# Attention and mixture of experts on eight cores: eight shared-expert groups ahead of the expert tiles and 24 behind them, expert choice in two parts, one-hots made by three engines

**Profiler page.** The page is one execution under the profiler, slowest core; times in us unless marked ns, Lnnn a source line. Parts: engine busy times, 40 slices in busy tenths (PEclk is TensorE's granted clock), DMA queues, the critical chain, the costliest instruction groups (busy, mean ns, idle before and its releaser), DMA issues.

```text
span 1588.4 us, 25400 instructions; the slowest of 8 cores (1554.3 to 1588.4 us)
## 1 busy us (share of the span) xinstructions
PE 1376.6 (87%) x8207; PEld 689.1 (43%) x8207; DVE 721.0 (45%) x1254; ACT 693.7 (44%) x1084; POOL 382.8 (24%) x419
## 2 busy tenths in 40 slices
PE   2788989899999999999989669999898999997373
PEld 2344444454544544545434324445454555543121
DVE  6465545364546445656558112222222222326657
ACT  6676766574646534555652113333332333320000
POOL 1000000000000011100014324444444445527431
PEclk9899999999999999999999889999999999998887
DMA  9665768699999999984309996865867485749997
GB/s 230 173 133 127 140 134 142 146 145 157 128 135 158 117 112 181 189 187 133 119 36 133 222 283 206 287 196 178 300 201 279 138 298 144 275 136 319 323 336 263
DMA packets 90238, 299.32 MB, mean 188 GB/s; under 512 B 25920, under 2 KB 30272, under 8 KB 79360
## 3 DMA queue, kind: packets, MB, share of 16 engines
q0 software_dynamic: 55408, 176.15, 54.3%
q1 hardware_dynamic: 34704, 121.56, 23.1%
HBM read 483.89 MB, written 116.92 MB: 378 GB/s over the span
## 4 chain that ended last, share of the span: by engine, by line
PE 61%; DMA 22%; DVE 6%; issue 5%; ACT 4%; POOL 1%; DVEq 0%; ACTq 0%; SPq 0%; another core or an unknown queue 0%; POOLq 0%
PE PS_PV L903 13%; PE PS_SE L1280 7%; PE PS_SO L1280 7%; PE PS_PV L1297 7%; PE PS_SO L877 6%; PE PS_SE L877 4%; DMA out<-OVB 4%; DMA OVB<-wup_d,WIDX 4%; PE PS_T L826 3%; PE PS_SE L920 3%; DMA ACC<-qk_img 3%; DMA x_d<-ACC 3%; DMA KV<-wdn_d,WIDX 2%; PE PS_SE L853 2%; DMA PTS<-xrow_d,TOKI 2%
## 5 line engine op out<-in xcount | busy, mean ns | idle before, releaser
L903 PE MATMUL PS_PV<-KV,PTS 128*128 128x512 bf16 x608 | 137.8, 379 | 0.0
L1349 ACT COPY PBF<-PS_T 128x1024 bf16<-128x1024 bf16 x79 | 80.0, 1012 | 128.0 <-PE PS_T L1254 128.0
L655 DVE SCALAR_TENSOR_TENSOR ACC<-ACC,SM,PS_PV 128x1024 f32<-128x1024 f32 x56 | 71.7, 1281 | 113.1 <-PE PS_PV L903 113.1
L1397 DVE COPY Q<-PS_PV 128x512 f32<-128x512 f32 x79 | 54.7, 692 | 143.8 <-PE PS_PV L1297 122.7
L538 POOL DMA_DIRECT2D wup_d<-w_img x32 | 16.8, 524 | 426.0 <-PE PS_SO L877 324.8
L781 ACT COPY PTS<-PS_T 128x1024 bf16<-128x1024 bf16 (+1 forms) x88 | 85.6, 972 | 75.4 <-PE PS_T L890 75.4
L903 PE MATMUL PS_PV<-VP,PTS 128*128 128x512 bf16 x480 | 108.8, 379 | 0.0
L1297 PE MATMUL PS_PV<-KV,STG 128*128 128x512 bf16 x424 | 101.2, 382 | 4.9 <-DMA KV<-wdn_d,WIDX 3.1
L877 PE MATMUL PS_SO<-KV,Q 128*128 128x512 bf16 x432 | 100.1, 385 | 0.0
L1383 DVE TENSOR_TENSOR STG<-STG,PS_SE 128x512 bf16<-128x512 f32 x40 | 27.5, 688 | 147.2 <-PE PS_SE L1280 146.9
L1355 ACT ACTIVATE STG<-PS_SO 128x512 f32<-128x512 f32 x47 | 28.1, 597 | 145.8 <-PE PS_SO L1321 85.7
(11 more groups left out here) (220 smaller groups left out, 2719.0 us busy)
## 6 DMA issues: line engine op xcount, KB each, us to landing
y_d<-Q SPq DMA_DIRECT2D x79, 512.0 KB
wup_d<-w_img POOLq DMA_DIRECT2D x32, 1024.0 KB, 28.1
STG<-x_seq SPq DMA_DIRECT2D x36, 512.0 KB, 13.1
wdn_d<-w_img POOLq DMA_DIRECT2D x16, 1024.0 KB, 28.2
ACC<-x_seq SPq DMA_DIRECT2D x28, 512.0 KB, 13.1
ACC<-x_own SPq DMA_DIRECT2D x19, 512.0 KB, 8.4
x_d<-ACC SPq DMA_DIRECT2D x16, 512.0 KB, 6.6
OVB<-x_d SPq DMA_DIRECT2D x16, 512.0 KB, 8.3
```

Source lines behind the costliest of these rows:

```text
L655: v.scalar_tensor_tensor(acc(m), acc(m), smc(C_ALPHA + N_RS[i] % 3), PS_PV[:, :], ALU.mult, ALU.add).then_inc(s_acc, 1)
L903: op = t.matmul(PS_PV[:, half * 512:(half + 1) * 512], src[:, kt * 128:(kt + 1) * 128], vslice(p, kt, half * 512, 512), start=(kt == 0), s ...
L1349: s.copy(lane2(XT, q, D), PXT).then_inc(s_xte, 1)
L1397: v.tensor_copy(lane2(YS, q, D)[:, 512:1024], PS_PV[:, 512:1024]).then_inc(s_yev, 1)
```

**Timings so far.**

- time, median of 3 runs (range): 1597.09 us (1591.96 to 1603.52)
- the profiled execution's own time: 1590.17 us
- its span on the slowest core, core 5 (spans of the 8 cores): 1588.4 us (1554.3 to 1588.4)
- busy: TensorE, VectorE, ScalarE, GpSimd: 87%, 45%, 44%, 24%
- core 5: last attention scores done, first shared group starts: 754.2 us
- core 5: last router logits reduced by VectorE: 821.1 us
- core 5: MSEL copied, the choice of experts over: 838.9 us
- core 5: one-hots begun, token matmuls done: about 858 us, 882.5 us
- core 5: first tile's up matmuls start: 906.7 us
- core 5: last tile's down matmuls done: 1420.8 us
- TensorE busy in 880 to 960 us of core 5: 53.0 of 80 us
- TensorE busy in 1400 to 1590 us of core 5: 116.6 of 190 us

**Computes.**

```python
# per layer; x is (2, 8192, 1024) float32
x = x + attention(layernorm(x))                # causal, one head, width 1024
xt = layernorm(x)
scores = softmax(xt @ gate_w.T)                # 16 experts in 4 groups
# best 2 groups by their maximum, then the best 4 experts inside them
weights, indices = top_k(masked(scores), 4)
y = sum_k weights[k] * (silu(xt @ w1[e]) * (xt @ w3[e])) @ w2[e]   # INTER = 512
z = (silu(xt @ ws1) * (xt @ ws3)) @ ws2                            # shared, 1024 wide
x = x + y + z
```

**Patch.** Eight of the 32 shared groups, and outputs for four of the 16 slots, stay ahead of the tiles; 24 groups and 12 outputs stand in the tail, there mixed one by one with the additions of expert rows. The six drain steps behind the attention hold no shared groups. Experts are chosen in two parts, 12 slots during the drain and four behind it. The one-hot of a pair's tile is made by VectorE, its product with the row number by ScalarE and with the slot number by GpSimd, in four pieces; the row one-hot is made in two. TOKI is made before the weight index WIDX, and the gathers of tile rows 0 and 1 wait for TOKI alone. The conversion of weights runs at one piece per attention step for the first 20 steps, and is over eight steps behind step 56. The slots are combined in plain order.

```diff
-NEARLY = 16
-NDRAIN = 6
+NEARLY = 8
 NSH = 32
+NFIRST = 12
...
-    for s in range(NSLOT + NDRAIN):
+    for s in range(NSLOT + 6):
         extra = []
         for kind, lag in (("norm2", 5), ("xh", 6), ("xl", 6), ("fin", 2), ("ft", 3), ("ov", 4),
                           ("gate", 6), ("ln2", 4), ("split", 5)):
             if 0 <= s - lag < NSLOT:
                 extra.append((kind, s - lag))
-        if s < NSLOT:
-            unit("qk", P0 + s, NSRC, NSRC, extra)
-        else:
-            unit("sh", s - NSLOT, NSRC, NSRC, extra)
-    out.append(("escore", 0))
-
-    early = [("sh", i) for i in range(NDRAIN, 13)]
-    early += [("rank", 0), ("sh", 13), ("z", 0), ("sh", 14), ("z", 1), ("sh", 15), ("z", 2),
-              ("z", 3), ("z", 4), ("token", 0), ("z", 5), ("z", 6), ("z", 7)]
+        if s == 19:
+            extra.append(("escore", 0))
+        if 18 <= s < 21:
+            extra.append(("choice", s - 18))
+        unit("qk" if s < NSLOT else None, P0 + s, NSRC, NSRC, extra)
+    out.append(("escore", 1))
+
+    early = [("sh", 0), ("sh", 1), ("sh", 2), ("rank", 0), ("sh", 3), ("sh", 4), ("sh", 5),
+             ("onehot", 0), ("onehot", 1), ("sh", 6), ("onehot", 2), ("onehot", 3), ("sh", 7),
+             ("z", 0), ("z", 1), ("token", 0), ("token", 1), ("z", 2), ("z", 3)]
...
-                    due = i * 38 // P0 if i <= P0 else 38 + (i - P0) * 6 // 16
+                    due = (i if i <= 20 else 20 + (i - 20) * 2 // 3 if i <= P0
+                           else min(3 * NEXP, 44 + (i - P0) // 2))
...
-                    if i >= 8 and nconv < 3 * NEXP:
-                        convert(nconv)
-                        nconv += 1
-                elif kind == "z" and i < 4:
+                elif kind == "onehot":
+                    for m in range(4 * i, 4 * i + 4):
+                        g.wait_ge(s_oht, i + 1)
+                        part = ONEHOT_M[:, m * 4 * NTILE:(m + 1) * 4 * NTILE]
+                        g.tensor_scalar(part, part, float(m), None, ALU.mult).then_inc(s_ohs, 1)
+                elif kind == "z" and i < 2:
...
+                elif kind == "choice":
+                    (choose_scores, choose_groups, choose_experts)[i](v, 0, NFIRST)
...
+                    s.wait_ge(s_lsub, i + 1)
+                    cols = slice(0, 16 * NFIRST) if i == 0 else slice(16 * NFIRST, 16 * NSLOT)
+                    s.activation(EXPS[:, cols], LOG[:, cols], AF.Exp).then_inc(s_escore, 1)
+                elif kind == "onehot":
+                    s.wait_ge(s_ohm, i + 1)
+                    cols = slice(i * 16 * NTILE, (i + 1) * 16 * NTILE)
+                    s.activation(ONEHOT_T[:, cols], ONEHOT_M[:, cols], AF.Identity,
+                                 scale=TAB[:, T_P:T_P + 1]).then_inc(s_oht, 1)
...
+        def choose_scores(v, lo, hi):
+
+            logits = LOG[:, 16 * lo:16 * hi]
+            if lo == 0:
+                v.wait_ge(s_tab, 16)
+                did(v.tensor_copy(UTRI, TAB[:, T_U:T_U + 128]))
+                did(v.memset(ONES, 1.0))
+            wait_copied(v, ("gate", hi - 1))
+            did(v.reduce_max(MX[:, lo:hi], b3(logits, 16), axis=AX.X))
+            after(v)
+            v.tensor_tensor(b3(logits, 16), b3(logits, 16), _bcast(MX[:, lo:hi], 16),
+                            ALU.subtract).then_inc(s_lsub, 1)
...
+        def route_vector(v):
+            S = NSLOT
+            choose_scores(v, NFIRST, S)
+            choose_groups(v, NFIRST, S)
+            choose_experts(v, NFIRST, S)
...
+            v.wait_ge(s_pv, NSTEP)
+            for i in range(4):
+                cols = slice(16 * i, 16 * (i + 1))
+                v.tensor_tensor(b3(ONEHOT_M, NTILE)[:, cols],
+                                _bcast(PF[:, K:2 * K][:, cols], NTILE),
+                                view(TAB[:, T_J:T_J + NTILE], (0, 16), (1, NTILE)),
+                                ALU.is_equal).then_inc(s_ohm, 1)
+            for i in range(2):
+                cols = slice(32 * i, 32 * (i + 1))
+                v.tensor_tensor(b3(ONEHOT_R, 128)[:, cols],
+                                _bcast(PF[:, 2 * K:3 * K][:, cols], 128),
+                                view(TAB[:, T_R:T_R + 128], (0, 32), (1, 128)),
+                                ALU.is_equal).then_inc(s_onehot, 1)
...
+            v.tensor_copy(TOKI[:, :], TOKF[:, 0:NTILE]).then_inc(s_place, 1)
...
+            g.wait_ge(s_place, 1)
+            rows(0)
+            rows(1)
             g.wait_ge(s_place, 2)
             g.wait_ge(s_tok, 1)
-            rows(0)
             up(0)
-            rows(1)
             up(1)
             down(0)
             rows(2)
             up(2)
             down(1)
-            for i in range(4, 8):
+            for i in range(2, 4):
...
+            for i in range(NEARLY, NEARLY + 8):
+                shared_group(i)
+            for m in range(4, NSLOT):
+                shared_out(m)
+                if m < 12:
+                    shared_group(2 * m + 8)
+                    shared_group(2 * m + 9)
...
+            def expert_row(n, k):
+
+                b, i = CBUF[n % NCB], 4 * n + k
+                v.wait_ge(s_g[i % NGB], 16 * (i // NGB + 1))
+                if k == 0:
+                    v.wait_ge(s_cb[n % NCB], 16 * (n // NCB + 1))
+                else:
+                    v.wait_ge(s_cadd, i)
+                v.scalar_tensor_tensor(b, GBUF[i % NGB], CK[:, i:i + 1], b,
+                                       ALU.mult, ALU.add).then_inc(s_cadd, 1)
+
+
+            for n in range(NSLOT):
                 for k in range(4):
-                    i = 4 * n + k
-                    col = 4 * ORDER[n] + k
-                    v.wait_ge(s_g[i % NGB], 16 * (i // NGB + 1))
-                    if k >= 1:
-                        v.wait_ge(s_cadd, i)
-                    v.scalar_tensor_tensor(b, GBUF[i % NGB], CK[:, col:col + 1], b,
-                                           ALU.mult, ALU.add).then_inc(s_cadd, 1)
-
-            for h in range(2):
-                for n in range(8 * h, 8 * h + 4):
-                    for i in range(2):
-                        shared_product(NEARLY + 8 * h + 2 * (n % 8) + i)
-                    combine(n)
-                for n in range(8 * h + 4, 8 * h + 8):
-                    combine(n)
-                    k = ORDER[n] - 8
-                    v.wait_ge(s_zl, k + 1)
+                    if n < 12 and k in (0, 2):
+                        shared_product(8 + 2 * n + k // 2)
+                    expert_row(n, k)
+                if n >= 4:
+                    v.wait_ge(s_zl, n - 3)
                     v.wait_ge(s_cadd, 4 * n + 4)
-                    v.tensor_add(CBUF[n % NCB], CBUF[n % NCB], pz(k)).then_inc(s_zadd, 1)
+                    v.tensor_add(CBUF[n % NCB], CBUF[n % NCB], pz(n - 4)).then_inc(s_zadd, 1)
```

More of the change, by code:

```diff
@@ L287, in build_program @@
         s_sel = sem("selected_pairs_set")
-        s_onehot = sem("onehots_set")
+        s_ohm = sem("tile_onehot_set")
+        s_oht = sem("tile_onehot_times_row_set")
+        s_ohs = sem("tile_onehot_times_slot_set")
+        s_onehot = sem("row_onehot_set")
         s_tok = sem("slot_tokens_done")
@@ L503, in early_sync @@
             for k in range(NSLOT + 3):
+                if k == NSLOT - 2:
+                    s.wait_ge(s_qk, NSTEP)
+                    s.dma_start(TAB, tabd).then_inc(s_tab, 16)
                 if k < NSLOT:
@@ L988, in early_tensor @@
                 elif kind == "token":
-                    wait_copied(t, TRB_USE[len(N_TRB)])
-                    t.wait_ge(s_onehot, 1)
-                    for j in range(4 * NSLOT):
+                    if i == 0:
+                        wait_copied(t, TRB_USE[len(N_TRB)])
+                        t.wait_ge(s_oht, 4)
+                        t.wait_ge(s_ohs, NSLOT)
+                    t.wait_ge(s_onehot, i + 1)
+                    for j in range(2 * NSLOT * i, 2 * NSLOT * (i + 1)):
                         op = t.matmul(PTOK[:, 0:2 * NTILE], ONEHOT_R[:, j * 128:(j + 1) * 128],
@@ new lines, in early_tensor, with after, did @@
+                    if i == 1:
+                        op.then_inc(s_tok, 1)
+        nroute = [0]
+        def after(v):
+            v.wait_ge(s_route, nroute[0])
+        def did(op):
+            op.then_inc(s_route, 1)
+            nroute[0] += 1
+        K = 4 * NSLOT
+        MX, SUM, INV = PF[:, 0:16], PF[:, 16:32], PF[:, 32:48]
+        GMAX, GRANK, GSEL = WRK[:, 0:K], WRK[:, K:2 * K], WRK[:, 2 * K:3 * K]
+        def choose_scores(v, lo, hi):
[9 more added lines that the diff above has]
+                            ALU.subtract).then_inc(s_lsub, 1)
@@ new lines, in choose_groups @@
+        def choose_groups(v, lo, hi):
+            n = hi - lo
+            exps, gsc = EXPS[:, 16 * lo:16 * hi], GSC[:, 16 * lo:16 * hi]
+            gmax, grank, gsel = (a[:, 4 * lo:4 * hi] for a in (GMAX, GRANK, GSEL))
+            v.wait_ge(s_escore, 1 if lo == 0 else 2)
```

(111 more changed lines are left out.)

164 lines of the change are left out of this document (22 added, 142 removed).

**Predicted.** Ahead of the tiles a chain from last router logits to gathers was to bound the time, not TensorE; in the tail, full DMA engines. Tiles 36 us earlier, 9 us lost: 1597 - 36 + 9 = 1570 us, from 1550 to 1594.

**After the run.** Change in run time: +1.2%.

The changed kernel takes 1.0125 times the time of the kernel before, with a 95% interval of 1.0092 to 1.0158: 1618.8 us median against 1600.3 us in the same comparison. It is slower by about 20 us, where 27 us less had been forecast.

A forecast was written before the change was run, and what follows sets the result against it.

The forecast's parts named there:

- The denser conversion of the weights at the start: At the kernel's start: converting weights at a denser pace may cost 1 us.
- The drain: Behind the attention: without six shared groups the last router logits come some 12 us earlier, not 21.
- The choice of experts in two parts: Behind the drain: choosing for four slots there in place of 16 is worth about 5 us.
- The one-hots: Ahead of the token matmuls: products and weight index leave VectorE's chain, GpSimd may finish last; 10 us gained.
- The first tile: Between 880 and 960 us: fewer accumulating stores and finished conversion shrink TensorE's 27 idle us by about 9.
- The tail: Behind the tiles: with the moved matmuls TensorE becomes the limit for eight slots, 8 us longer.
- The fear of a low clock: In the tail: clock of 0.66 to 0.75 assumed; as strongest counter-case, matmuls staying at low clock cost 35 us.

**Why the prediction was wrong.**

The time was to fall by 27 us and rose by about 20. **Three terms ahead of the expert tiles failed; undoing all three gave the gain.** On the mean of the eight cores the one-hots came out 31 us worse than forecast, the drain 23 us and the start 15.5 us. With the old pace of the weight conversion put back, the changed kernel took 1.0018 (0.9975 to 1.0061) of the kernel before in place of 1.0125. With two more parts undone, the products of the one-hots with the slot number made by VectorE and six shared groups put back into the drain, it took 1564.1 us, 0.9772 (0.9691 to 0.9853). So the conversion is worth about 1.1% of the time, and the other two together about 2.5%: they are the larger part of the miss. That the changed kernel is slower than the one before has the denser conversion as its main cause, the one part whose undoing alone brought the time back (1.0018); that the forecast gain is missing has mostly the other two. With the products alone undone the ratio was 1.013, with the groups alone 1.015, although the mean over the cores of the end came 10 and 20 us earlier. The likely reason is that the time is that of the slowest core, and that some cores are late from the start while the new pace stands.

**The denser conversion of the weights at the start had been allowed 1 us, with no row behind it.** That step failed: the start became 16.5 us longer on the mean and 30 us on half of the cores. At one piece per attention step (2 MB read, 1 MB written), the first 20 steps hold 20 pieces in place of 13. These steps also load and normalise x. On four of eight cores VectorE waited 52 to 59 us for these loads in place of at most 4, and step 20 began at 340 to 343 us in place of 301 to 307. On core 4 the median load of x took 20.6 us from issue to landing in place of 14.5. The DMA engines of that core had been 0.54 to 0.77 busy from 80 to 240 us, so free share on average did not help. Why it did not is argued and not shown: the loads of x wait for staging buffers and come in bursts, and a burst beside a piece lands late. The Trainium skill, "DMA: Bandwidth & Descriptors", section "Issuing engines are not separate DMA queues", says that transfers issued by SyncE and by GpSimd run on the same 16 engines and interleave; the longer landing of SyncE's loads beside GpSimd's conversion agrees with it. It does not explain why only half of the cores are late; that stays open.

The kernel before with nothing but the new pace took 1.0138 (1.0094 to 1.0182) of its time. That this equals the loss of the whole change is in part chance: on the mean over its cores the end came 8 us later than before, in the changed kernel 23.

**The drain, the stretch from the last attention scores to the last router logits, was to become 12 us shorter and became 11 us longer** (76.1 to 87.1 us). The step that failed: six groups of 3.45 us, 21 us, were taken out, and 12 of them counted as gained, 9 being left to the latency of a slot and to the choice. There was nothing to gain. The groups stood in a wait: each of the first five drain steps has about 4 us between the router logits of one slot and the transposes of the next one's split, in which TensorE has nothing else, and a group fills it down to 0.5 us. Without them the granted clock of the drain on core 5 was 0.73 in place of 0.95, and 16 matmuls took up to 6.2 us in place of 3.6. With six groups put back, the drain took 79.6 us. The 3.5 us that remain over 76.1 may be the part of the choice that now sits in the drain; it was not tried apart.

**The choice of experts in two parts was to gain 5 us and gained 10** behind the last logits (17.9 to 7.7 us), and 2 more in the ranks. The mechanism is right and the size too small; up to 3.5 us of it may come back in the drain.

**The one-hots were to gain 10 us and lost 21** (25.1 to 45.9 us from the pair positions to the token matmuls). The step that failed is the price of the part handed to GpSimd. It was seen that GpSimd might finish last, but its cost was read from one multiplication of 512 columns, 1.36 us, and its place in the order was not looked at. The 16 products took 25.9 us on GpSimd, where VectorE had needed 2.5 us for them before the change. The last two shared products stand in the middle of them and behind them in GpSimd's program order, so the first shared output waited 25.6 us, and the token matmuls behind it. With the products on VectorE they took 3.6 us, and the stage 28.6 us. With six groups in the drain as well and the old pace of conversion, it took 18.5 us, less than before the change.

**The first tile was to follow the tokens sooner, with 9 us gained; it was 11** (30.7 to 19.4 us), and the kernel before with the new pace alone shows 9.6 of them. That part was right in size, and seems to be the conversion's being out of the way rather than the missing accumulating stores.

**The tail was to be 8 us longer and was not** (163.9 and 163.3 us). The limit stayed with the DMA engines. The fear of a low clock had the sign wrong: with more work TensorE waits less between matmuls, and its clock over the tail of core 5 is 0.90 in place of 0.82.

With the three losses undone the end came 24 us earlier than before the change, on the mean over the cores. That gain lies ahead of the tiles: 9 us in the choice, 4 in the ranks, 7 in the one-hots and 11 up to the first tile, less 3 in the drain. The tail grew by 3 us for 41 us of moved matmuls. What the moved matmuls and the other parts bring each was not tried apart.

**What to carry to other kernels.**

A matmul group in a latency-bound stretch is free if it sits in a wait, and here was worth more than nothing, since it kept the clock up; before moving it, look at what ends the wait before the next instruction. Work handed to a second engine takes its place in that engine's order: check what already queues there and who waits for it. With eight cores and the slowest one counting, compare the same step on all cores: a mean or one core's page does not show that half of them are late. And judge an edit by its stage and by the mean over the cores as well as by the time: two edits that were worth 10 and 20 us on that mean left the time as it was until a third loss was undone.

**What the runs showed of the hardware.**

- Denser background DMA makes some cores late and not others in the same execution: step 20 at 306 to 313 us on four cores and at 340 to 343 on four, with the same program and amounts of data. In all four traces with the new pace (step 20 at 334 us or later counted as late) each pair of neighbours, 0 and 1, 2 and 3, 4 and 5, 6 and 7, has a late core, and only once has a pair two. Which of the two it is changes between executions of one kernel: the spans of cores 0 and 1 in the changed kernel were 1562 and 1606 us in one and 1605 and 1566 us in the next. From 80 to 300 us the late cores of the changed kernel moved 138 to 142 GB/s and their neighbours 158 to 161. That the two share something is a guess from this pattern; what decides between them is open.
- A one-input product of 128x316 bf16 took 0.22 us on VectorE (3.57 us for 16) and 1.07 us on GpSimd with VectorE idle (8.53 us for 8). Beside VectorE's row one-hots, two instructions of some 4.6 us, two of the products took 4.6 us each. The Trainium skill, "SBUF — State Buffer", section "Who interferes with whom", says that a VectorE instruction with two SBUF inputs contends with a GpSimd one that reads SBUF; that a product here lasts as long as the one-hot beside it agrees with it. With the slot products on VectorE, GpSimd's shared products (1.36 us before) took up to 5.5 us beside VectorE's one-hots.
- TensorE's granted clock over the drain of core 5 was 0.95 before, with six groups in it, 0.73 without them and 0.94 with them put back.
